# Alternating the key blocks of scores and mixtures in sparse attention on eight cores

**Profile.** One profiled execution on the slowest core, in us unless ns is written; L12 is line 12 of the kernel. 1 busy time (PEld: TensorE's weight loads), 2 busy tenths in 40 slices (PEclk: granted clock), 3 DMA queues, 4 the chain that ended last, 5 costly groups with the idle time before them and its releaser, 6 DMA issues.

```text
span 1362.8 us, 21688 instructions; the slowest of 8 cores (1348.5 to 1362.8 us)
## 1 busy us (share of the span) xinstructions
PE 1002.3 (74%) x7475; PEld 654.4 (48%) x7475; DVE 810.0 (59%) x1120; ACT 793.2 (58%) x1034; POOL 136.2 (10%) x243
## 2 busy tenths in 40 slices
PE   2883565554665656877356778999999999999995
PEld 0222555553655632323134455777776664444442
DVE  0001777544876464767656775776787889454235
ACT  2324888565875664455767875776765642324731
POOL 1011011110000000001123321010000000000000
PEclk9886667675787878988778988999999999999998
DMA  9998899998757988776577994887884743945214
GB/s 283 337 336 283 263 336 323 311 316 226 200 187 264 332 300 302 249 284 244 179 272 266 330 339 164 292 299 243 286 285 164 238 156 106 343 148 182 104 77 170
DMA packets 63531, 341.33 MB, mean 250 GB/s; under 512 B 7728, under 2 KB 7984, under 8 KB 34352
## 3 DMA queue, kind: packets, MB, share of 16 engines
q0 software_dynamic: 32368, 200.03, 42.6%
q1 hardware_dynamic: 31056, 139.91, 31.1%
HBM read 322.61 MB, written 17.83 MB: 250 GB/s over the span
## 4 chain that ended last, share of the span: by engine, by line
PE 41%; DMA 23%; DVE 13%; ACT 11%; issue 11%; DVEq 0%; ACTq 0%; POOL 0%; SPq 0%; POOLq 0%
PE pb L886 16%; DMA mem<-x_far 14%; PE pb L820 10%; PE pb L835 6%; DVE mem L914 4%; DMA mem<-xo_t 3%; ACT mem L1526 3%; DMA mem<-wv 3%; ACT mem L1512 2%; PE pb L605 2%; PE pb L748 2%; PE pb L609 2%; PE pb L607 2%; ACT mem L1647 1%; DMA mem<-wup 1%
## 5 line engine op out<-in xcount | busy, mean ns | idle before, releaser
L605 PE MATMUL pb<-mem 128*128 128x104 bf16 (+3 forms) x992 | 212.6, 260 | 175.2 <-DVE mem L914 165.8
L820 PE MATMUL pb<-mem 128*128 128x256 bf16 x2048 | 250.8, 282 | 36.9 <-ACT mem L1647 32.3
L914 DVE SCALAR_TENSOR_TENSOR mem<-mem 128x2048 bf16<-128x2048 f32 (+2 forms) x82 | 176.7, 2164 | 153.1 <-ACT mem L1526 152.7
L820 PEld LDWEIGHTS pb<-mem 128*128 128x128 fp8e4 x2048 | 204.5, 101 | 79.3 <-issue 42.0
L886 PE MATMUL pb<-mem 128*128 128x512 fp8e4 x1024 | 221.5, 379 | 0.0
L605 PEld LDWEIGHTS pb<-mem 128*128 128x128 bf16 x992 | 120.8, 122 | 192.9 <-issue 186.2
L607 PE MATMUL pb<-mem 128*128 128x104 bf16 (+3 forms) x992 | 213.4, 261 | 0.0
L609 PE MATMUL pb<-mem 128*128 128x104 bf16 (+3 forms) x992 | 213.3, 261 | 0.0
L1526 ACT ACTIVATE mem<-mem 128x2048 bf16<-128x2048 f32 (+2 forms) x81 | 145.2, 1801 | 88.3 <-DMA mem<-xo_t 27.5
L1512 ACT ACTIVATE mem<-mem 128x1440 f32<-128x1440 f32 x80 | 112.1, 1402 | 123.8 <-DMA mem<-x_far 123.6
L1647 ACT ACTIVATE mem<-mem 128x2048 fp8e4<-128x2048 f32 x64 | 127.3, 1994 | 77.8 <-DVE mem L1159 71.5
(11 more groups left out here) (148 smaller groups left out, 1116.8 us busy)
## 6 DMA issues: line engine op xcount, KB each, us to landing
mem<-wdn POOLq DMA_DIRECT2D x64, 1024.0 KB, 6.8
mem<-wup POOLq DMA_DIRECT2D x62, 1024.0 KB, 9.5
mem<-x_far POOLq DMA_DIRECT2D x80, 720.0 KB, 9.7
mem<-wup_park SPq DMA_DIRECT2D x96, 256.0 KB, 4.5
mem<-wq SPq DMA_DIRECT2D x16, 1024.0 KB, 11.7
mem<-wk_t SPq DMA_DIRECT2D x16, 1024.0 KB, 10.4
mem<-wv SPq DMA_DIRECT2D x16, 1024.0 KB, 8.9
mem<-wo SPq DMA_DIRECT2D x16, 1024.0 KB, 9.6
```

Of the source, the lines that this page charges most:

```text
L605: te.matmul(out, lh, rh, start=first, stop=False, skip_group_check=skip)
L820: mm = te.matmul(pb[b][:, 0:256], ups[n % 4][:, cc * 128:(cc + 1) * 128], xq[:, q * 4096 + cc * 256:q * 4096 + cc * 256 + 256], start=(cc ...
L914: v_s.up(ve.scalar_tensor_tensor(dst, src, 1.0, halves(it)[0][0:dst.shape[0], 0:dst.shape[1]], AX.bypass, AX.subtract), it)
```

**Timings so far.**

| | before |
|---|---|
| time, median of 3 runs | 1362.43 us (1361.98 to 1366.27) |
| the profiled execution's own time | 1364.39 us |
| its span, slowest core (core 1) | 1362.8 us |
| cores | 1348.5 to 1362.8 us |
| granted TensorE clock, cores | 0.867 to 0.882 |
| PE / DVE / ACT busy, share of the span | 74% / 59% / 58% |
| DMA, mean over the span | 250 GB/s |
| chain that ended last | PE 41%, DMA 23%, DVE 13%, ACT 11%, issue 11% |

**Computes.**

```python
q, k, v = heads(x @ wq + bq), heads(x @ wk + bk), heads(x @ wv + bv)   # 16 heads of 128
scores = einsum('bhqd,bhkd->bhqk', q, k) / sqrt(128)
mask = (i % 10 == 0) & (j >= i) & (j < i + 10)
probs = softmax(scores * mask, axis=-1)      # over all 8192 keys
ctx = einsum('bhqk,bhkd->bhqd', probs, v)
x = layernorm(x + ctx @ wo + bo)
h = square(relu(hbitlinear(x, w_up)))        # Hadamard, 8-bit activations, ternary weights
out = layernorm(x + hbitlinear(h, w_down))
```

**Change tried.** Mixtures between the last scores.

The order of the items becomes t0 to t8, then x0, t9, x1, t10, x2, t11, x3, t12, then x4 to x12. All engines follow it. The chunks of `x_far` stay at two for each score, so those of t9 to t12 run between a mixture's split and the reading of its result (`keep_mix`); the last 8 go with the mixtures x5 to x12 rather than x0 to x7. The mixtures 0 to 4 all use banks 4 to 7. The softmax of the first two batches moves a little earlier in the order of items, and that of the last batch goes behind the split of x5. The work itself is the same.

```diff
@@ -38,10 +38,19 @@
 LATE = {2: 1, 3: 5, 4: 10, 5: 15, 6: 20, 7: 25}
 
 
+def _keys():
+
+
+    seq = [("t", w) for w in range(9)]
+    for w in range(4):
+        seq += [("x", w), ("t", 9 + w)]
+    return seq + [("x", w) for w in range(4, NWIN)]
+
+
 def _items():
 
     seq = [("q", i) for i in range(NCH)] + [("k", i) for i in range(NH)]
-    seq += [("t", w) for w in range(NWIN)] + [("x", w) for w in range(NWIN)]
+    seq += _keys()
     return seq + [("v", i) for i in range(NCH)] + \
         [("o", i) for i in range(NH)] + [("f", NT - 1)]
 
@@ -334,7 +343,7 @@
 
         def mb(w, k):
 
-            return 4 - w % 2 * 4 + k
+            return (0 if w > 4 and w % 2 else 4) + k
 
         def xqb(t, k):
 
@@ -627,25 +636,26 @@
                     p.up(mm, ("gq", h, k) if k < 3 else ("k", h))
                     seen_by[b] = (v_at, ("gq", h, k))
 
-            def scores(bi):
+            def scores(w):
+                bi = min(w // 4, 2)
                 w0, nb = SBATCH[bi]
                 bk = bi % 2
-                claim(bk)
-                if bi == 0:
+                if w == w0:
+                    claim(bk)
+                if w == 0:
                     te.wait_ge(v_at.sem, v_at["gq", NH - 1, 3])
                     te.wait_ge(v_at.sem, v_at["beta", 3])
-                for w in range(w0, w0 + nb):
-                    out = pb[bk][:, (w - w0) * KW:(w - w0 + 1) * KW]
-                    te.wait_ge(v_s.sem, v_s["t", w])
-                    xh = halves(("t", w))
-                    for cc in range(NCH):
-                        g0 = cc * GW + w * 128
-                        three(out, [g[:, g0:g0 + 128] for g in (ghi, glo)],
-                              [x[:, cc * KW:(cc + 1) * KW] for x in xh],
-                              cc == 0, False)
-                    p.up(te.matmul(out, beta[0:1, w * 128:(w + 1) * 128],
-                                   ones[0:1, 0:KW], start=False, stop=True),
-                         ("t", w))
+                out = pb[bk][:, (w - w0) * KW:(w - w0 + 1) * KW]
+                te.wait_ge(v_s.sem, v_s["t", w])
+                xh = halves(("t", w))
+                for cc in range(NCH):
+                    g0 = cc * GW + w * 128
+                    three(out, [g[:, g0:g0 + 128] for g in (ghi, glo)],
+                          [x[:, cc * KW:(cc + 1) * KW] for x in xh],
+                          cc == 0, False)
+                p.up(te.matmul(out, beta[0:1, w * 128:(w + 1) * 128],
+                               ones[0:1, 0:KW], start=False, stop=True),
+                     ("t", w))
                 seen_by[bk] = (v_at, ("s", bi))
 
             def probs(bi):
@@ -679,15 +689,17 @@
                     p.up(mm, ("g", w, k) if k < 3 else ("x", w))
                     seen_by[b] = (v_at, ("g", w, k))
 
-            scores(0)
-            scores(1)
-            probs(0)
-            scores(2)
-            probs(1)
-            for w in range(8):
-                mix(w)
-            probs(2)
-            mix(8)
+            for kind, w in _keys():
+                if (kind, w) == ("t", 8):
+                    probs(0)
+                if (kind, w) == ("x", 3):
+                    probs(1)
+                if (kind, w) == ("x", 8):
+                    probs(2)
+                if kind == "t":
+                    scores(w)
+                elif w < 9:
+                    mix(w)
 
             te.wait_ge(v_at.sem, v_at["dg"])
             for i in range(4):
@@ -1031,13 +1043,15 @@
                             [[128, 4], [QW, NH], [1, i]]),
                         apx(ghi, o, dims), AX.subtract), ("g", w, k))
 
-            for w in range(NWIN):
-                ve.wait_ge(d_w[ITEMS.index(("t", w)) % 3].sem,
-                           d_w[ITEMS.index(("t", w)) % 3]["t", w])
+            def sum_own(w):
+                ve.wait_ge(*loaded(("t", w)))
                 v.up(ve.tensor_reduce(
                     xo_s[:, w * NCH:(w + 1) * NCH],
                     apx(slot_of(("t", w)), 0, [[KW, NCH], [1, KW]]),
                     AXL.X, AX.add), ("own", w))
+
+            for w in range(9):
+                sum_own(w)
                 low_item(("t", w))
                 if w == 3:
 
@@ -1048,22 +1062,27 @@
                     softmax(0)
                 if w == 7:
                     shares(0)
-                if w == 9:
+            low_probs(0)
+            for w in range(4):
+                low_item(("x", w))
+                if w == 3:
+                    low_probs(1)
+                sum_own(9 + w)
+                low_item(("t", 9 + w))
+                if w == 0:
                     softmax(1)
-                if w == 10:
-                    low_probs(0)
-                if w == 11:
+                if w == 1:
                     shares(1)
-            low_item(("x", 0))
-            softmax(2)
-            low_probs(1)
-            for w in range(NWIN):
-                if w >= 1:
-                    low_item(("x", w))
-                    low_mix(w - 1)
-                if w == 1:
+                low_mix(w)
+            low_item(("x", 4))
+            for w in range(5, NWIN):
+                low_item(("x", w))
+                if w == 5:
+                    softmax(2)
+                low_mix(w - 1)
+                if w == 6:
                     shares(2)
-                if w == 2:
+                if w == 7:
                     ve.wait_ge(v.sem, v.n)
                     v.up(ve.tensor_tensor(
                         apx(diag, 0, [[128, NWIN], [1, 128]]),
@@ -1576,22 +1595,28 @@
                             [[128, 4], [QW, NH], [1, i]]),
                         ACT.Copy), ("g", w, k))
 
-            for w in range(NWIN):
+            for w in range(9):
                 high(("t", w))
                 far(46 + 2 * w, 48 + 2 * w)
                 if w == 6:
                     exps(0)
-                if w == 10:
+            probs(0)
+            for w in range(4):
+                high(("x", w))
+                if w == 1:
                     exps(1)
-                    probs(0)
-            high(("x", 0))
-            exps(2)
-            probs(1)
-            for w in range(NWIN):
-                if w >= 1:
-                    high(("x", w))
-                    keep_mix(w - 1)
-                far(72 + w, 73 + w)
+                if w == 3:
+                    probs(1)
+                high(("t", 9 + w))
+                far(64 + 2 * w, 66 + 2 * w)
+                keep_mix(w)
+            high(("x", 4))
+            for w in range(5, NWIN):
+                high(("x", w))
+                keep_mix(w - 1)
+                far(67 + w, 68 + w)
+                if w == 5:
+                    exps(2)
                 if w == 8:
                     probs(2)
                     probs(3)
```

**Forecast.** The prediction took the DMA engines to limit the last scores and the engines' own chain the mixtures; pairing them gives -21 + 6 + 3 + 1 = -11 us, so 1351 us, range 1342 to 1361.

**Outcome.** Change in run time: -0.66%.

The changed kernel takes 1356.09 us (median of 10 runs), the kernel before 1364.03 us in the same series. The ratio is 0.9934, with a 95% interval of 0.9918 to 0.9950: about 9 us faster.

What follows compares the result with a forecast made beforehand.

Steps and rivals of the forecast that it cites:

- The pairs save 21 us: t9 to t12 with x0 to x3, 60.9 us before, were to take 40 us as four pairs, removing 21 us.
- the pairs' 40 us: Four mixture-and-score pairs: loading 11.1 MB at 267 to 318 GB/s takes 35 to 42 us, taken as 40.
- The late column sums give back 6 us: Late mixtures: four column sums moved there, at 1.4 us each plus the accumulator read, cost about 6 us.
- The last softmax gives back 3 us: At mixture x5: the last batch's softmax now delays it, allowed 3 us.
- The rest keeps its pace: Mixtures x4 to x12 and all that follows keep their pace, 52.8 us from x4 to v0, and shift whole.
- the 9 of the sum: From x4 to the values: the forecast's give-backs of 6 us for late column sums and 3 us for the softmax.
- The up weights, loaded later, cost 1 us in the values: Value stage: up-weight loads start later, after the last chunk, and meet the value weights, costing 1 us.
- The way to slower that the prediction named: In the pairs: sums awaiting chunks delay mixture reading, late sums and up weights cost 10 us; 1372 us, slower chance 0.08.

**Why the prediction was right.**

The main cause of the 9 us: four mixtures now run on engines that had waited while the last scores were limited by loads. ScalarE's waits for loads in this stretch fell from 14.6 to 2.1 us in the mean of the cores. The four scores and four mixtures take 38.2 us instead of 57.3, at a DMA share of 0.99, where the mixtures had left a third of the DMA time unused. When half of each column chunk was loaded from the first score on, in both orders, with the engines' work unchanged, the same reordering was worth 3.5 us up to the last value split instead of 12.7, and 3.0 us in the mean span of the cores instead of 9.7. So about 70% of the gain goes when the loads are lightened. What the rest is stays open: with half chunks the old order still waited 6.0 us for loads there, the new one 0.2, so it can be DMA time too. The Trainium skill, "Perfetto Trace Analysis", section "Optimization Strategy", says that a kernel whose most contended engine changes over time may gain by interleaving those regimes; this trace agrees, with 19 us in that stretch.

Point by point (a pair is one mixture and one score):

- *The pairs save 21 us.* On the slowest cores of the two profiled executions (the profiled cores below) 60.9 us became 38.7, 22 us; over all cores 19. The size was right, its reason only half, and that is partly luck. I took the pairs' 40 us from their bytes over the DMA rate. But with half chunks the pairs took 37.9 us with the DMA engines 0.74 busy: the chain of splits, products and readings needs about as long as the loads, an estimated 37 to 40 us for 11.1 MB at the 303 and 279 GB/s that were moved where ScalarE did wait for loads. Only with a third chunk in each pair did the loads clearly hold them up: 46.8 us, at a DMA share of 0.99 and 303 GB/s.
- *The late column sums give back 6 us.* Too much. By ScalarE's splits the steps from the ninth mixture on, which had no sum before, did grow by 6.4 us on the profiled cores. But with the items alternated, moving only the sums lengthened the stretch from the fifth mixture to the values by 0.9 us at VectorE's splits (61.8 to 62.7) and 2.4 at ScalarE's (57.4 to 59.8). ScalarE runs ahead of VectorE there: on the profiled cores it began the first value split 6.3 us earlier before the change and 4.9 after, so part of what it loses does not reach VectorE.
- *The last softmax gives back 3 us.* With the items alternated and the sums left where they were, the same stretch was 4.4 us longer than before (61.8 against 57.4), so this much comes with the order. VectorE's work on the last batch (softmax, shares and the diagonal, 6.1 us) stood between the first and the fourth mixture and now stands between the sixth and the ninth; that it makes the 4.4 us is argued, not shown, as no run moved it alone.
- *The rest keeps its pace.* Nearly. The step after the split of the fifth mixture is 3.8 us shorter on the profiled cores, since the fourth is already read and the column sum of that step is gone. From the fifth mixture to the values 5.3 us were lost over all cores, not the 9 of the sum.
- *The up weights, loaded later, cost 1 us in the values.* They did not: 70.4 us against 70.8.

The terms give -19 + 5 and small ones, 12.7 us less at the last value split, where the prediction had 11. That the total came near is partly luck: the pairs saved 2 us less than forecast and the give-backs were 5 us rather than 10. At the first up product the gain in the profiled executions is still whole, 13.0 us in the mean of the cores; the up products take 428.0 us rather than 426.4, and the mean span is 11.5 us shorter. Over all timed runs the mean span fell by 9.7 us, in line with the 9 us of the slowest core: the profiled execution, the fastest of its series, shows about 2 us too much. Why the up products took longer is open.

The order alone brings half. The column sums moved late in the old order: 1368.51 us, 3 us slower than before. The items alternated with the sums left where they were: 1363.32 us, which the time of the slowest core cannot tell from before, while the mean span fell by 4.8 us. Moving the sums brings the other half, and only together with the order: with a third chunk in the pair ScalarE waited 7.1 us for loads rather than 2.1, and the late mixtures, at a DMA share of 0.71, have the DMA time for it.

The way to slower that the prediction named, sums that wait for chunks and hold up the reading of the mixtures, hardly came: in one pair read in full ScalarE waited 1.0 us of 9.2, for products and not for loads, and in all four pairs of that core 1.1 us for loads.

**What to carry to other kernels.**

Where a stretch limited by loads stands next to one limited by its own chain, add up for the joined step both its loads and the busy time of each engine: expect about the larger; here the two nearly met, at 37 to 40 us, and the joined step took 38.2. Whatever rode along in both stretches has to be placed anew, or the joined step exceeds one limit. Read a give-back from the same boundary in both orders: a step that moved across it looks like a gain or a loss of its neighbour. And take the price of a piece of work from a run that moves it alone: here one engine's steps grew by 6.4 us around the sums, and the stretch by 0.9 to 2.4.

**What the runs showed of the hardware.**

A full DMA share is not one rate. In the pairs a share of 0.99 moved 282 GB/s, with a third chunk 303, and later in the changed kernel 343 (first line: in the pairs; second: output weights and up weights, 1 MB each, at the end of the value stage):

```profile
320.00:340.00 20.00, 14.10 (x211) 13.40 (x210) 16.23 (x16) 14.82 (x19) 1.59 (x3) 0.84 0.99 281
460.00:480.00 20.00, 10.14 (x168) 9.74 (x165) 12.15 (x30) 12.95 (x23) 1.06 (x2) 0.84 1.00 343
```

The Trainium skill, "HBM Reference", section "Specifications (TRN2)", gives about 358 GB/s for a core when both cores of a memory domain stream. The second stretch comes near it, the pairs stay 76 GB/s below with the share as full. Why the mixture items (80 partitions of 8 KB) and the scores' loads move more slowly was not tried. Nor does a full share show that the loads set the pace: in the pairs, at 0.99, ScalarE waited 1.1 of 38.7 us for loads, and in the last four scores before, at 0.99 too, 18.4 of 34.2.
